# A graph network on one core: sums over edges kept in PSUM, one bank per block of nodes

**Profile.** How to read it: one execution, slowest core, us unless ns; L and a number is a source line. 1 busy time by engine, 2 the same in 40 slices (tenths; PEclk the granted TensorE clock), 3 DMA queues, 4 the chain that set the end, 5 groups by cost and what they waited for, 6 DMA issues and landing times. The chain is left out here.

```text
span 7182.7 us, 81594 instructions
## 1 busy us (share of the span) xinstructions
PE 5444.4 (76%) x18223; PEld 3376.9 (47%) x18223; DVE 4509.7 (63%) x11056; ACT 1125.4 (16%) x3582; POOL 4763.5 (66%) x4726
## 2 busy tenths in 40 slices
PE   5878999669666666247777888778888877787788
PEld 3445777545444444123334777433333344554544
DVE  5555555568666666658887666954444455555548
ACT  0000000352222222136663000200000000000014
POOL 6777666668777777767774000877777777777750
PEclk8667777989887888679998555976655678888869
DMA  5554444334999999368886333443333354444435
GB/s 152 155 153 149 133 133 133 111 103 143 303 310 308 307 311 308 110 184 240 241 238 174 99 102 93 132 123 104 104 103 104 104 116 135 134 131 134 133 117 180
DMA packets 700020, 1175.49 MB, mean 164 GB/s; under 512 B 108183, under 2 KB 494340, under 8 KB 699428
## 3 DMA queue, kind: packets, MB, share of 16 engines
q0 software_dynamic: 228896, 646.14, 30.4%
q1 hardware_dynamic: 462020, 492.18, 22.1%
q10 hardware_dynamic: 8640, 31.95, 1.5%
HBM read 882.33 MB, written 287.53 MB: 163 GB/s over the span
## 5 line engine op out<-in xcount | busy, mean ns | idle before, releaser
L1995 PE MATMUL l_sums<-big 128*128 128x256 f32 x3520 | 1596.1, 560 | 431.8 <-DMA big<-x_rows,idx_tab 211.6
L1995 PEld LDWEIGHTS l_sums<-big 128*128 128x128 f32 x3520 | 769.8, 256 | 1259.5 <-DMA big<-x_rows,place_tab 698.2
L1139 POOL DMA_INDIRECT bin_rows<-staging,place_tab x832 | 1008.0, 1212 | 294.4 <-issue 243.3
L455 POOL DMA_INDIRECT big<-in_x,idx_tab x880 | 885.1, 1006 | 342.1 <-issue 229.2
L1971 POOL DMA_INDIRECT big<-x_rows,idx_tab x880 | 873.3, 992 | 268.9 <-issue 238.1
L1033 POOL DMA_INDIRECT big<-kv_rows,idx_tab x880 | 859.5, 977 | 283.2 <-issue 226.8
L1971 POOL DMA_INDIRECT big<-x_rows,place_tab x880 | 851.2, 967 | 278.4 <-issue 252.4
L473 PE MATMUL l_sums<-big 128*128 128x257 f32 x1760 | 727.6, 560 | 133.9 <-DMA big<-in_x,idx_tab 106.1
L1395 PE MATMUL ws_sums<-big 128*128 128x264 f32 x1760 | 577.8, 454 | 298.1 <-DVE big L1416 175.6
L2015 DVE TENSOR_TENSOR big<-l_sums,big 128x256 f32 x880 | 372.9, 424 | 554.3 <-PE l_sums L1995 546.4
L1073 PE MATMUL es_q<-big 128*128 x1760 | 688.4, 491 | 8.7 <-DVE big L1099 5.5
(11 more groups left out here) (276 smaller groups left out, 7141.0 us busy)
## 6 DMA issues: line engine op xcount, KB each, us to landing
v_edge<-big SPq DMA_DIRECT2D x880, 128.0 KB, 4.4
big<-v_edge SPq DMA_DIRECT2D x440, 256.0 KB, 3.8
bin_rows<-big SPq DMA_DIRECT2D x110, 520.0 KB
sims<-bin_rows SPq DMA_DIRECT2D x110, 520.0 KB
staging<-in_edges ACTq DMA_DIRECT2D x60, 520.0 KB
gate_rows<-big SPq DMA_DIRECT2D x49, 512.0 KB, 3.3
big<-gate_rows SPq DMA_DIRECT2D x49, 512.0 KB, 3.3
staging<-in_edges SPq DMA_DIRECT2D x44, 520.0 KB
```

Of the source, the lines that this page charges most:

```text
L455: pool.indirect_dma_start(ring[:, u, 0:D], None, table, bass.IndirectOffsetOnAxis(ap=k.idx[:, s:s + 1], axis=0)).then_inc(s_row[u], 16)
L1139: pool.indirect_dma_start(k.bin_rows, bass.IndirectOffsetOnAxis(ap=k.place[:, c:c + 1], axis=0), k.staging[:, g % 2, j, :], None).then_inc ...
L1995: pe.matmul(sums[u % 4][:, 0:D], onehot[:, u % HALF, :], ring[:, u, :], start=True, stop=True).then_inc(s_sum, 1)
```

**Starting point.**

- median of three runs: 7185.92 us
- the profiled execution: 7184.75 us, its span 7182.7 us
- busy: PE 5444.4 us (76%), DVE 4509.7 (63%), ACT 1125.4 (16%), POOL 4763.5 (66%): mean granted clock 0.764

**Reference program.**

```python
agg   = segment_sum(h[src], dst)                    # layer 0: gather rows, sum by target
sim   = einsum('hed,hed->eh', q[:, dst], k[:, src]) # layer 1: a score per edge and head
attn  = softmax over the edges of one target
agg   = segment_sum(attn * v[src], dst)             # layer 1: weighted sums by target
sum3d = segment_sum(edge_attr @ W_sum, src)         # layer 2: sums by SOURCE of 128 features
inp_in  = segment_sum(xl[src], dst) / count         # layer 3: two gathers,
inp_out = segment_sum(xl[dst], src) / count         #   one by target, one by source
gates = inputs @ W_ih.T + hidden @ W_hh.T           # layer 3: a GRU step
```

**Change tried.**

- The five summing stages no longer add on VectorE. One PSUM tile of four banks holds the sums of four consecutive blocks; TensorE accumulates every step of a block into the block's bank (`start=False`), at an address from a register. `clear_banks` sets the four banks to zero by four matmuls at the start. When the last step of a block is done, ScalarE copies the bank to SBUF and writes zeros into it (`take_banks`: two copies for each of 49 blocks).
- TensorE therefore loads the block numbers (`load_steps`) and waits, each step, until the bank is free: a wait against a register's value. The tables hold the block number plus one, and two rows of block ends are new (`k.ends`, `k.bin_ends`).
- In `bin_positions`, the eight small matmuls of each `rank` become one, on a table that VectorE spreads beforehand (`widen`).
- `EARLY_OCTS` goes from 42 to 33: nine octs are scattered in `weighted_sums` instead of `softmax_weights`. There, SyncE instead of ScalarE issues the octs' loads, one per 12 steps instead of 14, in its queue of value loads; VectorE instead of ScalarE makes the one-hots and copies the weights beside the products.
- In `last_gathers`, VectorE instead of ScalarE copies the folded weights, scales the rows and copies the transposed ones. Several clearings of SBUF sums are gone.

```diff
-EARLY_OCTS = PROJECT_OCTS + 12
+EARLY_OCTS = PROJECT_OCTS + 3
+WS_PACE = 12
+def bank_of(block, width):
+    return bass.ds((block % BANKS) * BANK, width)
+def clear_banks(pe, k, sums, zeros, s_sum, s_free):
+    for b in range(BANKS):
+        pe.matmul(sums[:, b * BANK:(b + 1) * BANK], zeros[:, 0:P], zeros[:, :], start=True, stop=True)
+    pe.sem_inc(s_free, BANKS)
+    pe.sem_inc(s_sum, 1)
+def take_banks(act, k, ends, sums, width, place, s_sum, s_taken, s_free, turn=0):
+    for w in range(NW):
+        at = (w + 1 + turn) % BANKS * BANK
+        act.wait_ge(s_sum, (ends[w] & STEP_BITS) + turn * STEPS)
+        act.copy(place(w), sums[:, at:at + width]).then_inc(s_taken, 1)
+        act.wait_ge(s_taken, turn * NW + w + 1)
+        act.copy(sums[:, at:at + width], k.zero[:, 0:1].to_broadcast([P, width])).then_inc(s_free, 1)
...
 # bin_positions: rank on TensorE, widen on VectorE
-            for j in range(OCT):
-                c = g * OCT + j
-                ins = pe.matmul(out[:, j * NW:(j + 1) * NW], base[:, c:c + 1].to_broadcast([NW, P]),
-                                k.ident[0:NW, 0:NW], start=False, stop=(j == OCT - 1))
+            pe.wait_ge(s_wide, g + 1)
+            pe.matmul(out[:, 0:OCT * NW], k.ones[0:NW, :], wide[:, g % 2, :, :].rearrange("v r w -> v (r w)"),
+                      start=False, stop=True).then_inc(s_spread, 1)
+        def widen(g):
+            dve.tensor_tensor(wide[:, g % 2, :, :], k.ident[0:NW, 0:NW].unsqueeze(1).to_broadcast([NW, OCT, NW]),
+                              base[:, g * OCT:(g + 1) * OCT].unsqueeze(2).to_broadcast([NW, OCT, NW]),
+                              ALU.mult).then_inc(s_wide, 1)
...
 # weighted_sums, SyncE
+                for n in range(s // WS_PACE, (s + 2) // WS_PACE):
+                    if EARLY_OCTS + 2 + n < OCTS:
+                        load_oct(sp, k, EARLY_OCTS + 2 + n)
 # weighted_sums, TensorE (the other stages alike)
-                if s >= 4:
-                    pe.wait_ge(s_acc, s - 3)
-                pe.matmul(sums[s % 4][:, 0:AW], onehot[:, s % HALF, :], weighted[:, s % HALF, :],
-                          start=True, stop=True).then_inc(s_sum, 1)
+                pe.wait_ge(s_free, node[s % U] & NODE_BITS)
+                pe.matmul(sums[:, bank_of(node[s % U], AW)], onehot[:, s % HALF, :], weighted[:, s % HALF, :],
+                          start=False, stop=True, skip_group_check=True).then_inc(s_sum, 1)
 # weighted_sums, VectorE
+            def hot(s):
+                if s >= HALF:
+                    dve.wait_ge(s_sum, s + QUAD - HALF + 1)
+                compare(dve, k, onehot[:, s % HALF:s % HALF + QUAD, :], None, k.dst[:, s:s + QUAD]).then_inc(s_hot, QUAD)
+                dve.tensor_scalar(weighted[:, s % HALF:s % HALF + QUAD, D:], k.sims[:, s * HEADS:(s + QUAD) * HEADS]...,
+                                  1.0, None, ALU.mult).then_inc(s_side, QUAD)
+            for s in range(0, STEPS, QUAD):
+                hot(s)
+                weigh(s)
+                weigh(s + 2)
...
 # attr_sums, VectorE
+            for s in range(0, STEPS, QUAD):
+                if s % OCT == 0:
+                    tables(s // OCT)
+                hot(s)
...
 # gate_parts, VectorE
+            if u == 0:
+                ...
+                dve.tensor_scalar(rows, k.acc[:, sum_window(it)], w.share[:, 1, it:it + 1], None, ALU.mult).then_inc(s_rows, 1)
+            if u == 5:
+                dve.wait_ge(s_turn, it + 1)
+                ...
+                dve.tensor_copy(turned, tps[:, :]).then_inc(s_turned, 1)
```

More of the change, by code:

```diff
@@ L214, in _ @@
             pe.wait_ge(s_ident, 2)
+            pe.matmul(ends_ps[:, :], ends, k.ident[0:NW - 1, 0:NW - 1], start=True, stop=True).then_inc(s_wps, 1)
             for t in range(RT):
@@ L440, in first_gather @@
         onehot = room.take([P, HALF, P])
-        sums = [psum(nc, ctx, f"l0_sums{i}", [P, 512]) for i in range(4)]
-        s_zero, s_hot, s_sum, s_acc = sems(nc, k, *(f"l0_{n}" for n in ("zero", "hot", "sum", "acc")))
+        zeros = room.take([1, BANK])
+        sums = psum(nc, ctx, "l0_sums", [P, BANKS * BANK])
+        s_zero, s_hot, s_sum, s_taken, s_free = sems(nc, k, *(f"l0_{n}" for n in ("zero", "hot", "sum", "taken", "free")))
         s_row, row0 = k.s_row, k.rows_before
@@ L1316, in weighted_sums @@
         weighted = room.take([P, HALF, AW])
-        distance = room.take([P, 2, QUAD, P])
         onehot = room.take([P, HALF, P])
-        sums = [psum(nc, ctx, f"ws_sums{i}", [P, 512]) for i in range(4)]
-        s_away, s_hot, s_weight, s_side, s_sum, s_acc, s_zero = sems(
-            nc, k, *(f"ws_{n}" for n in ("away", "hot", "weight", "side", "sum", "acc", "zero")))
+        zeros = room.take([1, BANK])
+        sums = psum(nc, ctx, "ws_sums", [P, BANKS * BANK])
+        s_zeros, s_hot, s_weight, s_side, s_sum, s_taken, s_free = sems(
+            nc, k, *(f"ws_{n}" for n in ("zeros", "hot", "weight", "side", "sum", "taken", "free")))
         s_v = sems(nc, k, *(f"ws_v{q}" for q in range(U // 2)))
@@ L1437, in attr_sums @@
         source = room.take([P, 2, OCT])
-        sums = [psum(nc, ctx, f"as_sums{i}", [P, 512]) for i in range(4)]
-        s_one, s_src, s_rel, s_hot, s_sum, s_acc, s_zero = sems(
-            nc, k, *(f"as_{n}" for n in ("one", "src", "rel", "hot", "sum", "acc", "zero")))
+        zeros = room.take([1, BANK])
+        sums = psum(nc, ctx, "as_sums", [P, BANKS * BANK])
+        s_zeros, s_one, s_src, s_rel, s_hot, s_sum, s_taken, s_free = sems(
+            nc, k, *(f"as_{n}" for n in ("zeros", "one", "src", "rel", "hot", "sum", "taken", "free")))
         s_in = sems(nc, k, *(f"as_in{n}" for n in range(RING)))
@@ L1753 @@
 FOLD_AT = 36
-CLEAR_TURN = IT - NW
 def gate_weights(k):
@@ L1952, in last_gathers @@
         onehot = room.take([P, HALF, P])
-        sums = [psum(nc, ctx, f"l3_sums{i}", [P, 512]) for i in range(4)]
-        s_hot, s_sum, s_acc, s_clear = sems(nc, k, *(f"l3_{n}" for n in ("hot", "sum", "acc", "clear")))
+        zeros = room.take([1, BANK])
+        sums = psum(nc, ctx, "l3_sums", [P, BANKS * BANK])
+        s_zeros, s_hot, s_sum, s_taken, s_free = sems(nc, k, *(f"l3_{n}" for n in ("zeros", "hot", "sum", "taken", "free")))
         s_row, row0 = k.s_row, k.rows_before
```

296 lines of the change are left out of this document (130 added, 166 removed).

**Predicted.** No changed stage was taken as bound by one engine's arithmetic: POOL paces gathers and softmax's tail, weighted sums are tied, attribute sums ping-pong between TensorE and VectorE. 7184.75 - 212 - 90 + 47 - 50 = 6880 us; range 6740 to 7040.

**Effect.** Run time went down by 6.2%.

The changed kernel takes 6745.23 us (median of eight runs, 6741.64 to 6756.25), the kernel before on the same chip 7187.82 us; the ratio is 0.938 [0.937, 0.939]. The forecast of 6880 was 135 us too high; the sign held, and so did the range, but only by 5 us. The profiled execution after took 6752.35 us, with a span of 6750.6 and a mean granted clock of 0.796.

The account below looks back on a forecast made before the run.

Parts of the forecast that it names:

- Softmax, -90: Softmax stage: with 24 scatters left it ends at its Exp, and the next stage starts 85 to 91 us earlier.
- Weighted sums, +47 forecast: Weighted sums: 568 scatters instead of 496, POOL sets the pace at 1.44 us each; 780 to 827 us.
- the hold: Weighted sums: scatters meeting VectorE instructions with both operands in SBUF stand until these end; 0.16 us added per scatter.
- the rival built on it (736 us): Weighted sums: scatters run free beside `tensor_tensor`, 736 us instead of 827, total 6789; chance 0.05.
- Attribute sums, -212 forecast: Attribute sums: without adds TensorE sets the pace at 0.43 us a step, lower clock; 598 to 386 us.
- the rise: Attribute sums: TensorE's clock rises as it no longer waits; 0.30 us a step, 272 instead of 386, total 6766; chance 0.11.
- First gather, -50 forecast: First gather, second part: fewer rank instructions bring TensorE below POOL's pace; 1.51 to 1.36 us a gather, 56 taken as 50.
- Last gathers, 0 forecast: Last gathers: POOL paces, so adds going and gate work moving to VectorE change nothing; bounds -15 to +20 us.
- The slower rival: Summing stages: the register wait makes TensorE's sequencer serial with matmuls, up to 0.29 us a step, total 7434; chance 0.08.
- The prediction's sign of being wrong: Wrong if TensorE's idle time in the sums is its own sequencer's, gathers' POOL waits for matmuls, or weighted sums pass 900 us.

Follow-up runs that it names:

- the run in which the form was changed: Changed kernel with the weighted sums' one-hots and weighing made by `scalar_tensor_tensor` instead of `tensor_tensor`; ratio 0.939, stage 793.0 us.
- the ring of five: Changed kernel with the attribute sums reading the binned rows through five buffers instead of three; ratio 0.939, stage 331.7 us.

**Why the prediction was right or wrong, step by step.**

**Softmax, -90: right.** Measured -90.5, with the Exp last, as forecast; the next stage gives it back.

**Weighted sums, +47 forecast, +11 measured: right mechanism, one term too large.** Scatters pace the stage and SyncE's queue ties the steps to them: without them it takes 456 us, and nine octs less take 97 us off. The term was the hold: 0.16 us a scatter forecast, 39 / 568 = 0.07 measured; with the longer pauses that makes 1.37 and not 1.44 us. That a scatter meets VectorE for 0.54 of the time came out: 321 of 568 began beside a product with two SBUF operands. That each then stands for 0.30 us did not: 130 did, by 0.30 on the mean, but 174 began in the product's last 0.21 us, where next to nothing is lost, and 17 in its first 0.04 and were not held. The rest of the sum was right, as 552 x 1.37 and 34 us at the end are 790.

The Trainium skill, page "SBUF — State Buffer", section "Who interferes with whom", infers that descriptor generation does not suffer under `tensor_tensor`; the rival built on it (736 us) did not come about. 23% of the scatters stood, and all of these began beside a `tensor_tensor` with two SBUF operands. The section's other rule, that any VectorE instruction with two SBUF inputs contends with GpSimd's reads, agrees with the run in which the form was changed (24%).

**Attribute sums, -212 forecast, -260 measured: the step that failed is the clock.** The forecast took 0.43 us a step at the lower level for all 880. The trace has that pace, but for the first ten microseconds alone; then the granted clock was 1.00. The weight that I gave to the rise, 0.11, was too small: the earlier trace rows showed 0.93 in a stage in which TensorE stood for 202 of 780 us, so pauses alone did not speak against it. The run with the adds put back gave 0.55 and 598.6 us again, so the old form of the stage, adds included, kept the clock low; by which of its effects on TensorE is not shown. The rival's own price was off as well: 272 us forecast for it, 339 measured. Its step of 0.30 us became 0.252, but the load of 16 registers, which I had spread over the steps at 0.08 each, stands in the open (67 us), and waits for one-hots and rows add 28. That at the higher clock the sequencer and not the matmul sets the step, as the forecast said, is shown by the second wait (median step 0.252 to 0.358 us) and by the waits taken away (0.224).

**First gather, -50 forecast, -75 measured: the cause was named wrongly.** I put all of it on the rank's 16 small instructions. With these in place and the adds gone, the gathers ran as fast. I had read TensorE as full there from its groups and left out that 41 of its 577 us were a wait for VectorE's marks, which lay among the adds. The size missed since I kept TensorE near full behind the change and added 0.03 us for `widen`; POOL's pace alone, 1.31 us, became the limit.

**Last gathers, 0 forecast, -23 measured.** That POOL paces the stage was right; the hold, which the sum put at nothing, was the neglected term. Gathers that begin while a one-hot is made fell from 294 to 197 of 1760 (the expectation's 279 and 148 leave some of them out), those of them that took over 1.00 us from 187 to 61, and the surplus of all gathers over 949 ns from 54 to 29 us: the difference is the gain. The run without one-hots took off another 18 us. That the adds' leaving shifted the one-hots' phase is an argument, not shown: no run put the adds back here, and the run without scatters had the longer stage without them.

**The slower rival, a sequencer in series with the matmuls**, did not come, but its cost is partly there: in the attribute sums the loads stand in the open, 0.08 us a step, where the rival had 0.29 with the waits. The sequencer's other work is not added to the matmuls: at the lower level it is hidden beside them, and at the higher it takes their place as the longer of the two. The prediction's sign of being wrong, idle time of TensorE that its own sequencer makes, came true for these 67 us, though the profile puts them down to VectorE. In the other four stages nothing of it shows in their lengths.

The sum: -432 measured, -305 forecast; the difference of 127 is 48 of the attribute sums, 36 of the weighted sums, 25 of the first gather, 23 of the last gathers, and -5 of attend_close. All four large misses have the same sign, so none made up for another.

**What to carry to other kernels.**

A term that rests on TensorE's clock should be worked out at both levels, and neither level given a small chance from TensorE's pauses alone: before, it was busy for 74% of the weighted sums at 0.93 and for 85% of the attribute sums at 0.55. Here this was the largest part of the miss. Where a gain is put down to one of two edits, the two half-changes are worth running: each alone brought nearly all of it, which my reading of the profile of before had not shown. And an idle time that names a transfer (64 us here) is worth its removal only when the engine that waits is the late one: the ring of five removed nearly all of it and gained nothing that could be measured.

**What the runs showed of the hardware.**

- A wait of TensorE against a register's value is not free at the higher clock: a second one for each step, an instruction of 51 ns, took the median step from 0.252 to 0.358 us, and three masks of 32 ns in four taken away brought it to 0.224. At the lower level the second wait left it at 0.43.
- In the run with two waits, the granted clock went to and fro between 0.50 and 1.00 through the whole stage (0.91 on the mean); with the adds it stayed mostly at 0.50, and with one wait at 1.00.
- The load of 16 registers (1.10 us) stops the steps behind it for 1.2 us each time when the sequencer is what paces them; in the version with one wait per four steps, for 0.9. The profile names another engine for this pause.
- A scatter that begins beside a VectorE instruction with two SBUF operands, `tensor_tensor` or `scalar_tensor_tensor`, ends 0.84 us after that instruction's end (771 of 771 that took over 1.05 us in the weighted sums of four traces). One that begins in the first 0.04 us of the instruction (17 in the changed kernel) or in its last 0.13 is not held.
- Fewer such instructions need not mean fewer held scatters: with the one-hots gone, the share of slow ones beside the weighing went from 33% to 72%, and the stage stayed as long (791.4 us).
